# Attention inside a macaron block: the transpose of the row maxima moves one pair of key blocks later

## The diff under test

The transpose and the row's copy go from position 8 to position 10, on TensorE and on ScalarE alike. The bank ring is worked out anew from the same constant. Nothing else changes; the first head's own row (`FIRST_MT_AT`) stays where it was.

```diff
-MT_AT = 8
+MT_AT = 10
 FIRST_MT_AT = 7
 OUT_AT = 6
 COPY_AT = 3
```

## The program it belongs to

```
q, k, v = to_heads(q), to_heads(k), to_heads(v)      # (B, 16, T, 8)
q = apply_rotary(q)
k = apply_rotary(k)
scores = einsum('bhqd,bhkd->bhqk', q, k) * SCALE
weights = softmax(scores, axis=-1)
attn = einsum('bhqk,bhkd->bhqd', weights, v)
...
x = x + 0.5 * ffn(layernorm(x))
x = x + attention(layernorm(x))
x = x + 0.5 * ffn(layernorm(x))
```

## The kernel as it stood

| | |
|---|---|
| median of 3 runs | 1288.42 us (1287.65 to 1290.66) |
| the profiled execution, its own time | 1290.57 us |
| its span in the profile | 1288.6 us |
| busy: TensorE matmul | 1251.0 us (97%) |
| busy: VectorE | 1105.9 us (86%) |
| busy: ScalarE | 799.7 us (62%) |
| maxima, VectorE, 512 instructions | 585.8 us |
| exponentials, ScalarE, 1024 instructions | 551.4 us |
| scores / maxima's scores / value products, TensorE | 323.2 / 319.9 / 331.1 us |

### One profiled run, no edit

How to read it: one execution, slowest core, us unless ns; L and a number is a source line. 1 busy time by engine, 2 the same in 40 slices (tenths; PEclk the granted TensorE clock), 3 DMA queues, 4 the chain that set the end, 5 groups by cost and what they waited for, 6 DMA issues and landing times.

```text
span 1288.6 us, 32041 instructions
## 1 busy us (share of the span) xinstructions
PE 1251.0 (97%) x10240; PEld 616.6 (48%) x10240; DVE 1105.9 (86%) x2306; ACT 799.7 (62%) x1540; POOL 142.5 (11%) x450
## 2 busy tenths in 40 slices
PE   6999999999969999999999999999999999999998
PEld 3666666676622222222222222222224777767776
DVE  7888867887799999999999999999984777777775
ACT  5432333333318999999999999999996323323332
POOL 1020122012221111111111111111110000000000
PEclk9999999999968999999999999999998999999999
DMA  7000110011120111010111010111110000000000
GB/s 213 1 26 25 50 50 25 25 50 50 50 74 22 44 32 41 31 41 31 41 31 41 31 41 31 41 31 41 32 50 29 25 21 28 28 27 26 9 10 9
DMA packets 52265, 48.49 MB, mean 38 GB/s; under 512 B 10080, under 2 KB 44768, under 8 KB 52192
## 3 DMA queue, kind: packets, MB, share of 16 engines
q1 hardware_dynamic: 52192, 47.61, 12.7%
HBM read 23.86 MB, written 23.33 MB: 37 GB/s over the span
## 4 chain that ended last, share of the span: by engine, by line
PE 90%; DVE 5%; issue 2%; ACT 2%; DMA 0%; DVEq 0%; SPq 0%; ACTq 0%
PE ps L789 24%; PE ps L937 22%; PE ps L922 21%; PE ps L776 16%; PE ps L746 2%; ACT probs L685 2%; PE ps L766 1%; DVE X L1127 1%; PE ps L710 1%; PE ps L889 1%; DVE mx L1270 1%; PE ps L753 1%; DVE act L1115 1%; PE ps L783 1%; DMA w<-w_t 0%
## 5 line engine op out<-in xcount | busy, mean ns | idle before, releaser
L1270 DVE TENSOR_REDUCE mx<-ps 128x1 f32<-128x1024 f32 x512 | 585.8, 1215 | 7.1 <-PE ps L889 3.2
L685 ACT ACTIVATE probs<-ps 128x512 f32<-128x512 f32 x1024 | 551.4, 600 | 37.0 <-PE ps L922 31.3
L614 ACT ACTIVATE sg<-ps,unscale 128x512 f32<-128x512 f32 x256 | 173.8, 687 | 307.3 <-PE ps L789 283.1
L937 PE MATMUL ps<-probs,vh 128*32 128x256 f32 x4096 | 331.1, 396 | 0.0
L922 PE MATMUL ps<-Q,K 51*128 51x512 bf16 x1024 | 323.2, 386 | 2.4 <-ACT probs L685 0.8
L889 PE MATMUL ps<-K,Q 48*128 48x512 bf16 x1008 | 319.9, 389 | 3.1 <-DVE mx L1270 2.8
L776 PEld LDWEIGHTS ps<-w,act 128*128 128x128 f32 x2048 | 247.9, 192 | 17.1
L776 PE MATMUL ps<-w,act 128*128 128x128 f32 x2048 | 249.0, 275 | 0.0
L1115 DVE SCALAR_TENSOR_TENSOR act<-ps,unscale,sg 128x512 f32<-128x512 f32 x256 | 183.4, 744 | 60.3 <-ACT sg L614 18.9
L789 PE MATMUL ps<-x_hi,w_hi 128*128 128x512 f16 x512 | 195.6, 382 | 9.4 <-DVE act L1115 6.4
L1127 DVE SCALAR_TENSOR_TENSOR X<-ps,rw,X 128x128 f32<-128x128 f32 (+1 forms) x512 | 143.9, 343 | 62.6 <-PE ps L776 62.0
(11 more groups left out here) (84 smaller groups left out, 609.9 us busy)
## 6 DMA issues: line engine op xcount, KB each, us to landing
o_parts<-ot SPq DMA_DIRECT2D x64, 128.0 KB, 1.9
q_stack<-parts SPq DMA_DIRECT2D x48, 128.0 KB, 2.3
k_stack<-parts SPq DMA_DIRECT2D x48, 128.0 KB, 2.3
Q<-q_stack SPq DMA_DIRECT2D x64, 96.0 KB, 2.3
K<-k_stack SPq DMA_DIRECT2D x64, 96.0 KB, 2.3
probs<-w_in SPq DMA_DIRECT2D x8, 256.0 KB, 4.7
att<-o_parts SPq DMA_DIRECT2D x16, 128.0 KB, 2.6
rden<-rdens SPq DMA_DIRECT2D x16, 128.0 KB, 2.5
```

Source lines behind the costliest of these rows:

```text
L614: nc.scalar.activation(sg[:, j, :], hid[2 * j], ACT.Silu, scale=unscale[:, e, 2 + j:3 + j]).then_inc(silu_done, 1)
L685: nc.scalar.activation(probs[:, kb % PSLOTS, j * CH:(j + 1) * CH], score[u][i], ACT.Exp, scale=SCALE).then_inc(probs_ready, 1)
L937: last = nc.tensor.matmul(opsum[u][VW * c:VW * (c + 1), :], vh[:, u % 2, kb, :], probs[:, kb % PSLOTS, c * QW:(c + 1) * QW], start=(kb == ...
L1270: nc.vector.tensor_reduce(mx[:, u % 2, t:t + 1], pair.rearrange("p a b -> p (a b)"), AX_X, ALU.max).then_inc(max_read, 1)
```

## Timing with the edit

Change in run time: -0.23%.

| | before | after |
|---|---|---|
| median, same chip, 21 runs each | 1287.45 us (1284.95 to 1290.66) | 1283.77 us (1281.59 to 1287.75) |
| ratio | | 0.9977, 95% interval 0.9969 to 0.9986 |
| profiled execution, its own time / span | 1290.57 / 1288.6 us | 1283.77 / 1281.8 us |

The account below looks back on a forecast made before the run. The prediction took VectorE's reduces as the floor of the attention heads; 0 to -1 us from that floor and 0 to +3 us around the transpose came close to nothing, giving 1288.8 us, range 1286.5 to 1295.0.

Parts of the forecast that it names:

- the sum: Over the attention heads: 0 to -1 us by the floor, 0 to +3 us around the transpose, so close to nothing.
- a floor of VectorE: In 62 attention heads: VectorE's reduces limit any gain from faster TensorE order to about 1 us in all.
- a larger loss around the transpose: In the attention heads: the loss around the transpose grows by up to 0.05 us a head, 0 to +3 us.
- The transpose costs as much one step later.: TensorE in each attention head: same transpose, copy and short ring, moved later, lose a similar 0.3 to 0.4 us.
- ScalarE has caught up with the copy of the output: ScalarE in each attention head: already caught up when the transpose comes, so moving it later leaves a similar loss.
- VectorE is a floor at 9.19 us a head; 1 us is all there is to win.: Attention heads: eight reduces at 1.149 us fill 9.19 us, leaving 0.01 to 0.02 us a head to win.
- The row's DMA comes in time.: Before the next head's first score: DMA issued at 708.4, needed at about 711.4; 3.0 us left, 96 KB loads take 2.3.

## Looking back

### Why the prediction was wrong

The prediction was 1288.8 us, with 1286.5 to 1295.0 as its range and 0.10 as the chance of faster by over 0.2%; the kernel took 1283.77 us against 1287.45, ratio 0.9977 (0.9969 to 0.9986), about 3 us faster.

**The main cause, which the prediction did not have.** In the kernel before, TensorE waits 0.76 us in the last of the 64 heads, and in its profiled execution the granted clock then falls from 1.00 to 0.50 (from 2.4 to 1.2 GHz) for about 10 us: that head takes 14.67 us instead of 9.68. The wait comes from two things that meet there. The last head leaves the row's place in the ring of banks empty, so two scores must wait for the exponentials two positions back instead of three; and right ahead of these exponentials ScalarE makes two early copies, 0.60 and 0.62 us. Moving the row's place from position 8 to 10 moves the short stretch of the ring away from these copies, and 0.44 us of wait are left, behind which the clock stays. Three runs show it. With only the last head's banks changed the kernel gained all (0.9977, 0.9964 to 0.9990); with everything but those banks changed it gained nothing (1.0005, 0.9997 to 1.0014), its wait was 0.76 us again and its clock 0.50; and with the banks of before and only the early copies moved two positions later, no such wait was left, the clock stayed at 1.00, and the ratio was 0.9978 (0.9967 to 0.9989). So it is the wait, not the banks themselves, that costs the time. Most of the cost is the half clock behind the wait: the wait itself became 0.3 us shorter, the last head 5.0 us.

Of the profiled executions, the two with the wait of 0.76 us took 14.67 and 13.89 us for the last head, the three without it 9.68, 9.68 and 9.31 us, a difference of 4.2 to 5.4 us. The ratio is worth only 3.0 us. Each kernel has one execution with a trace, and the executions of one kernel differ. The mean granted clock of the others gives a hint. It was 0.987 or more in 27 of 41 executions of the three kernels without the long wait (the change, only the last head's banks changed, only the copies moved), and in 6 of 48 of the two with it (6 of 36 of the kernel before, 0 of 12 with all but the last head's banks changed). The mean isn't a sure sign of the last head, though. The traced execution of the kernel after had 0.985, and its last head ran at 1.00; what lowered its mean is the stretch ahead of the heads. The kernel before, then the kernel after (length, busy us of the engines, granted clock, DMA share, GB/s):

```profile
340.00:400.00 60.00, 49.66 (x252) 20.79 (x249) 48.81 (x92) 19.57 (x34) 14.42 (x23) 0.74 0.24 66
```

```profile
340.00:400.00 60.00, 52.48 (x256) 21.16 (x255) 47.87 (x89) 19.78 (x35) 15.08 (x27) 0.69 0.24 66
```

The three other traces have 0.74 there too. That the kernel before does without the fall in some executions, and that the ratio averages over them, fits these numbers and is not shown.

The Trainium skill, in "TensorE: Matmul & The Clock Gate", section "What's actually happening", states that the clock is set by how busy TensorE has been recently, and that the point at which it changes varies from run to run. The two traces with the fall agree with the first: it comes about 0.9 and 1.8 us behind the end of the wait. No two traces of one kernel show the second here.

**Where the sum failed.** It added 0 to -1 us for a floor of VectorE and 0 to +3 us for a larger loss around the transpose, both over 62 like heads. The last head, which has no row, no maxima and early work of the next layer in it, got no term, and so stood at nothing without a reason; in the traces it was worth 5.0 us. The timeline of 970 to 988 us of the kernel before shows the 0.76 us, the doubled matmuls and the place of the early copies, all beside the constant that the change moves. The clock row of the page with its 8 at slice 31 pointed there.

**"The transpose costs as much one step later."** Nearly right: a step is two positions, and the two steps around the transpose took 2.56 us before and 2.53 after, and a head 9.19 to 9.20 us before and 9.17 to 9.18 after, outside the seam between rounds of four heads. The prediction held that ScalarE has caught up with the copy of the output when the transpose comes at position 8; the 0.02 to 0.03 us a head may be what had not been caught up, which was not tested. A round of four heads went from 36.83 to 36.76 us, in both kernels that moved the transpose, and stayed at 36.83 in the two changed kernels that left it. That is 0.98 us over 14 rounds by the traces, and no run resolved it in the time.

**"VectorE is a floor at 9.19 us a head; 1 us is all there is to win."** Wrong as a floor, right by luck as a size. The prediction took an unbroken run of reduces on the timeline, 1.149 us from one to the next, for VectorE at its limit. The kernel before, then the kernel after, timelines of VectorE:

```profile
559.03 61.16 DVE L1270 TENSOR_REDUCE mx<-ps 128x1 f32<-128x1024 f32 x53
```

```profile
558.84 62.18 DVE L1270 TENSOR_REDUCE mx<-ps 128x1 f32<-128x1024 f32 x54
```

(61.16 - 1.21) / 52 is 1.153 us from one to the next, (62.18 - 1.21) / 53 is 1.150. So short a stretch depends on where it is cut; from 430 to 900 us the means are 1.151 before and 1.149 after. They hold short waits that the timeline merges into the run: in both traces three of four reduces start 1.13 us behind the one before, and the pages put 7.1 us of idle time ahead of the reduces before and 5.2 after. Eight at 1.13 us would be 9.05 us, an estimate, less than the 9.17 of a head after the change. The gain of 0.07 us over a round of four heads was about the 1 us that the false floor left.

**"The row's DMA comes in time."** Right: the next head's first score began 2.99 us behind the issue and waited for ScalarE, as in every plain step, and not for the row. The prediction had 3.0 us; it set against them the 2.3 us of loads of 96 KB, where the row is a transfer of 6 KB.

**What is chance.** The profiled execution after reached the first output copy 1.00 us earlier than before. The two kernels that leave the transpose at position 8 and differ from the kernel before in the last head alone reached it at 399.35 and 400.02 us, against 401.06, so this says nothing of the change.

### What to carry to other kernels

When a constant sets the place of a step in a loop, look first at the iterations where the step is missing or has other work beside it: here about 3 us came from the last of 64 heads, and 1 us by the traces, which no time resolved, from the rest. Where the granted clock dips late in a kernel, look at what TensorE waited for just ahead of the dip; here a wait of 0.76 us stood ahead of about 10 us at half clock. If a ring of buffers keeps a place for something that the last iteration doesn't have, that iteration still pays for the place. An unbroken run of instructions on a merged timeline does not show that the engine is at its limit; compare the start-to-start times of single instructions.

### What the runs showed of the hardware

A short wait stood ahead of a long stretch at half clock: in the last head, the granted clock fell to 0.50 behind 0.76 us of idle TensorE in both traces that had it, and stayed at 1.00 behind 0.44 us in both traces that had that. At half clock a pair of scores took 1.03 us instead of 0.60, and a block of value products 1.08 instead of 0.64. In the kernel before, the clock fell at about 976.97 us, ahead of the router product at 977.83, so that product did not set off the fall there; in the kernel that had all but the last head's banks changed, it fell while the product ran. Whether such a wait is followed by a fall in every execution was not tried.
